# One pipeline of head-group units over both attentions and all batches, with the other work placed in its steps

### Which function is being tuned?

```python
x = L0_attn_x                                         # (4, 1024, 128)
# causal attention block
n = layernorm(x)
q, k, v = n @ Wq + bq, n @ Wk + bk, n @ Wv + bv       # 16 query heads of 8, 4 key heads
o = softmax(where(causal, q @ k.T / sqrt(8), -1e10)) @ v
x = x + layernorm((layernorm(o) * ln_g + ln_b) @ Wo + bo)
# second block: unmasked attention and experts on layernorm(x)
s = layernorm(x)
h = ln(s + attention(s), ln1_g, ln1_b)                # 16 heads of 8, no mask
gates = softmax(h @ gW + gb); w = gates where top 2, else 0
y = sum_e w[e] * (relu(h @ W1[e] + b1[e]) @ W2[e] + b2[e])   # 8 experts, 128 -> 256 -> 128
x = x + layernorm(ln(h + y, ln2_g, ln2_b))
```

### What was edited?

The text of the kernel is rewritten as one sequence of 448 steps over all 32 units of both attentions, interleaved by batch (`ORDER`). Everything else, which is the projections, outputs and experts, is cut into pieces, and `Schedule` gives each piece a step: at most one piece with TensorE work per step before step `LAST - LEAD`, two after it. The row maxima run 22 steps ahead instead of one unit and 5 steps, from the same loaded copy of queries and keys as the scores (one set of `QB`, `KB` with 4 buffers in place of two sets with 2). The probabilities `PR` have 3 buffers instead of 4. The side pieces use the same PSUM banks as the attention: pieces of two banks ("wide") share the two pairs of the scores, pieces of one bank ("narrow") share the three of the row maxima. The values stay in SBUF. Normalisations move from DVE to POOL (DVE keeps the statistics), the root from ACT to a power on POOL; so do the residuals' additions, the gains, the split of the queries and that of the maxima. The maxima of a unit are transposed by one matmul, not eight, and pass through DRAM. The loops over units are written out.

```diff
@@ constants and the two plans @@
-LEAD = 5
-RING = 3
-MEANWHILE = 8
-PRING = 4
-TSLOT = 4
...
-class Plan:
...
+WIDE, NARROW = 2, 3
+AC = 4
+NARROW_BANK = 5
+LEAD = 22
+QRING, VRING, PRING = 4, 3, 3
+OPENING = 14
+ORDER = [(a, b, g) for a, b, gs in
+         ((0, 0, range(4)), (0, 1, range(4)), (0, 2, range(3)), (1, 0, range(4)), (0, 2, range(3, 4)),
+          (1, 1, range(4)), (0, 3, range(4)), (1, 2, range(4)), (1, 3, range(4))) for g in gs]
+PREPS = [(0, 0), (0, 1), (0, 2), (1, 0), (1, 1), (0, 3), (1, 2), (1, 3)]
+OUTS = [(0, 0), (0, 1), (1, 0), (0, 2), (1, 1), (0, 3), (1, 2), (1, 3)]
...
+AT = []
+for u_, (a_, _, _) in enumerate(ORDER):
+    BASE.append(len(AT))
+    AT += [(u_, s_) for s_ in range(len(STEPS[a_]))]
+LAST = len(AT)
+ROWS_END = [BASE[u] + len(STEPS[ORDER[u][0]]) - 1 - LEAD for u in range(len(ORDER))]
...
+class Schedule:
+    def __init__(self):
+        self.side, self.load, self.step = {}, {}, {}
+        done = {}
+        t = self.prep(0, -LEAD - OPENING, False)
+        done[0] = t
+        t = self.prep(1, -LEAD + 1)
+        t = self.prep(2, t)
+        outs_end = 0
+        for a, b in OUTS:
+            t = max(outs_end, batch_end(a, b) + 3)
+            if a == 0:
+                t = self.out(b, t)
+                outs_end = t + 4
+                j = PREPS.index((1, b))
+                self.prep(j, t + 4)
+                if j == 4:
+                    self.prep(5, batch_end(0, 2) - 6)
+            else:
+                outs_end = self.front(b, t)
+        end = 0
+        for b in range(B):
+            end = self.experts(b, end)
+        self.end = max(self.side) + 1
+        for t in self.side:
+            self.side[t].sort(key=lambda piece: self.rank[piece])
+    rank = {}
+    def put(self, piece, t, heavy=True):
+        if heavy:
+            while self.load.get(t, 0) >= (1 if t < LAST - LEAD else 2):
+                t += 1
+            self.load[t] = self.load.get(t, 0) + 1
+        self.side.setdefault(t, []).append(piece)
+        self.step[piece] = t
+        self.rank[piece] = len(self.rank)
+        return t
+    def prep(self, j, t, apart=True):
+        gap = lambda k: k if apart else 1
+        self.put(("prep", j, "ln"), t, False)
+        t = self.put(("prep", j, "xt"), t + gap(4))
+        t = self.put(("prep", j, "q", 0), t + gap(2))
+        t = self.put(("prep", j, "q", 1), t + 1)
+        t = self.put(("prep", j, "k", 0), t + 1)
+        t = self.put(("prep", j, "k", 1), t + 1)
+        self.put(("prep", j, "second"), t + gap(3), False)
+        t = self.put(("prep", j, "v", 0), t + 1)
+        t = self.put(("prep", j, "v", 1), t + 1)
+        return self.put(("prep", j, "store"), t + gap(4), False)
...
+    def experts(self, b, t):
+        t = max(t, self.step[("moe", b, "ft")] + 2)
+        pieces = []
+        for m in range(NC * E + 1):
+            for f in range(2):
+                if m < NC * E:
+                    pieces.append(("H", m, f))
+                if m and not f and m % E == 1:
+                    pieces.append(("b", m // E))
+                if m:
+                    pieces.append(("S", m - 1, f))
+        for piece in pieces:
+            if piece[0] == "b":
+                t = max(t, self.step[("moe", b, "wt")] + 2)
+                if b:
+                    t = max(t, self.step[("moe", b - 1, "put", piece[1])] + 2)
+            elif piece == ("S", 0, 0):
+                t = max(t, self.step[("moe", b, "b", 0)] + 1)
+            t = self.put(("moe", b, *piece), t)
+            if piece[0] == "S" and piece[1] % E == E - 1 and piece[2]:
+                c = piece[1] // E
+                self.put(("moe", b, "ln5", c), t, False)
+                self.put(("moe", b, "ln6", c), t + 5, False)
+                self.put(("moe", b, "put", c), t + 8, False)
...
@@ buffers @@
-        QS = [sb(f"QS{p}", [P, 2, N], BF16) for p in range(2)]
-        KS = [sb(f"KS{p}", [P, 2, N], BF16) for p in range(2)]
-        QR = [sb(f"QR{p}", [P, 2, N], BF16) for p in range(2)]
-        KR = [sb(f"KR{p}", [P, 2, N], BF16) for p in range(2)]
+        QB = [sb(f"Q{k}", [P, 2, N], BF16) for k in range(QRING)]
+        KB = [sb(f"K{k}", [P, 2, N], BF16) for k in range(QRING)]
+        PR = [sb(f"PR{k}", [P, HG, CH]) for k in range(PRING)]
+        mrow = sb("mrow", [NT * 4 * MROWS, P], BF16)
...
@@ PE: the loop over all steps @@
+            for t in range(FIRST, END):
+                for u in range(len(ORDER)):
+                    if ROWS_END[u] + 2 == t:
+                        maxima(u)
+                rows = -LEAD <= t < LAST - LEAD
+                if t == -LEAD:
+                    pe.wait_ge(halves_ready, 64)
+                if rows:
+                    row_pair(t, 0)
+                if -1 <= t < LAST - 1:
+                    scores(t + 1, 0)
+                    scores(t + 1, 1)
+                if rows:
+                    row_pair(t, 2)
+                for piece in side(t):
+                    if piece[0] == "prep":
+                        project(piece)
+                    else:
+                        outputs(piece)
+                        experts(piece)
+                if 1 <= t <= LAST:
+                    values(t - 1)
...
@@ DVE: the loop over all steps @@
+            for t in range(FIRST, END):
+                for u in range(len(ORDER)):
+                    if ROWS_END[u] + 2 == t:
+                        maxima(u)
+                if -LEAD <= t < LAST - LEAD:
+                    u, s = AT[t + LEAD]
+                    for r in range(4):
+                        row_max(u, 4 * s + r)
...
@@ ACT: the loop over all steps @@
+            for t in range(FIRST, END + 1):
+                if 0 <= t < LAST:
+                    exps(t, 0)
+                    exps(t, 1)
+                if 2 <= t <= LAST + 1 and chunk_end(*AT[t - 2]):
+                    copy_outputs(t - 2)
...
@@ GpSimd: the normalisation (before: on VectorE with the root on ScalarE), and the three-way split of the maxima @@
+            def normalise(piece, dst, src, tiles):
+                no = ln_no[piece]
+                pool.wait_ge(stats_ready, no + 1)
+                st, of = bnst[no % 2], slice(tiles.start, tiles.stop)
+                mean_e, sq_e, mean_o, sq_o = (st[:, of, k] for k in (1, 2, 4, 5))
+                G.tensor_tensor(nmean[:, of], mean_e, mean_o, ALU.add)
+                G.tensor_tensor(dif[:, of], mean_e, mean_o, ALU.subtract)
+                ch.link(G.tensor_tensor(var[:, of], sq_e, sq_o, ALU.add))
+                G.tensor_tensor(dif[:, of], dif[:, of], dif[:, of], ALU.mult)
+                G.tensor_scalar(nmean[:, of], nmean[:, of], -0.5, 0.0, ALU.mult, ALU.add)
+                ch.link(G.tensor_scalar(var[:, of], var[:, of], 1.0 / D, EPS, ALU.mult, ALU.add))
+                ch.link(G.tensor_scalar(dif[:, of], dif[:, of], 0.25, 0.0, ALU.mult, ALU.add))
+                ch.link(G.tensor_tensor(var[:, of], var[:, of], dif[:, of], ALU.add))
+                ch.link(G.tensor_tensor(rstd[:, of], var[:, of], mhalf[:, of], ALU.pow))
+                for t in tiles:
+                    ins = G.tensor_scalar(dst[:, t * D:(t + 1) * D], src[:, t * D:(t + 1) * D], nmean[:, t:t + 1],
+                                          rstd[:, t:t + 1], ALU.add, ALU.mult)
+                return ins
...
```

More of the change, by code:

```diff
@@ new lines, with steps_of @@
+WIDE, NARROW = 2, 3
[9 more added lines that the diff above has]
+OUTS = [(0, 0), (0, 1), (1, 0), (0, 2), (1, 1), (0, 3), (1, 2), (1, 3)]
+def steps_of(a):
+    return [(c, kt) for c in range(NC) for kt in range(NT) if a == 1 or kt * P < (c + 1) * CH]
@@ new lines, in rows_of @@
+def rows_of(a):
+    out = []
+    for qt in range(NT):
+        for half in range(NC):
+            width = min(CH, (qt + 1) * P - half * CH) if a == 0 else CH
+            if width > 0:
+                out += [(qt, half, width, g, hp) for g in range(2) for hp in range(2)]
+    return out
+STEPS = [steps_of(a) for a in range(2)]
+ROWSOF = [rows_of(a) for a in range(2)]
+BASE = []
+AT = []
+for u_, (a_, _, _) in enumerate(ORDER):
+    BASE.append(len(AT))
+    AT += [(u_, s_) for s_ in range(len(STEPS[a_]))]
@@ new lines, with side @@
+PLAN = Schedule()
+FIRST, END = -LEAD - OPENING, max(PLAN.end, LAST + 8)
+def side(t):
+    return PLAN.side.get(t, ())
+wide_no, narrow_no, ln_no = {}, {}, {}
+WIDE_PIECES = {"xt", "q", "k", "yt", "ft", "H"}
+NARROW_PIECES = {"v", "l", "o", "w", "lg", "wt", "b", "S"}
+for t_ in range(FIRST, END):
+    for u_ in range(len(ORDER)):
+        if ROWS_END[u_] + 2 == t_:
+            narrow_no[("max", u_)] = len(narrow_no)
+    if -LEAD <= t_ < LAST - LEAD:
+        u_, s_ = AT[t_ + LEAD]
+        for r_ in range(4):
+            narrow_no[("row", u_, 4 * s_ + r_)] = len(narrow_no)
+    if -1 <= t_ < LAST - 1:
+        for g_ in range(2):
+            wide_no[("T", t_ + 1, g_)] = len(wide_no)
+    for piece_ in side(t_):
+        if piece_[2] in WIDE_PIECES:
+            wide_no[piece_] = len(wide_no)
```

(156 more changed lines are left out.)

1411 lines of the change are left out of this document (606 added, 805 removed).

### What did one profiled run look like?

How to read it: one execution, slowest core, us unless ns; L and a number is a source line. 1 busy time by engine, 2 the same in 40 slices (tenths; PEclk the granted TensorE clock), 3 DMA queues, 4 the chain that set the end, 5 groups by cost and what they waited for, 6 DMA issues and landing times.

```text
span 1719.1 us, 33296 instructions
## 1 busy us (share of the span) xinstructions
PE 1488.3 (87%) x11520; PEld 621.7 (36%) x11520; DVE 1387.0 (81%) x3053; ACT 1002.7 (58%) x1211; POOL 42.3 (2%) x32
## 2 busy tenths in 40 slices
PE   4478999999999745499999999999999998999997
PEld 2223343434444324112222222222222224777775
DVE  4487888888888477599999999999999953657686
ACT  3315666666666733207777777777777786444342
POOL 2200000000000000200000000000000000000000
PEclk8658999999999877659999999999999999999999
DMA  5954424242423123912222222222222201000000
GB/s 110 228 142 101 88 47 88 45 88 45 87 45 76 26 44 89 260 46 43 45 45 45 45 45 44 47 53 43 51 47 46 48 15 32 1 14 13 1 13 25
DMA packets 134586, 103.74 MB, mean 60 GB/s; under 512 B 80616, under 2 KB 93808, under 8 KB 134512
## 3 DMA queue, kind: packets, MB, share of 16 engines
q1 hardware_dynamic: 134512, 102.76, 29.0%
HBM read 65.04 MB, written 36.70 MB: 59 GB/s over the span
## 4 chain that ended last, share of the span: by engine, by line
PE 55%; DVE 28%; issue 6%; SPq 5%; ACT 4%; DMA 2%; DVEq 0%; ACTq 0%
DVE mx L760 19%; PE PS L695 19%; PE PS L639 14%; PE PS L1171 6%; PE PS L1160 6%; ACT PR L821 3%; PE PS L676 2%; PE PS L349 2%; PE PS L648 2%; SPq L851 1%; DMA KR<-k_st 1%; DVE bnst L289 1%; DVE nat L316 1%; SPq L913 1%; PE PS L531 1%
## 5 line engine op out<-in xcount | busy, mean ns | idle before, releaser
L760 DVE TENSOR_REDUCE mx<-PS 128x1 f32<-128x512 f32 (+3 forms) x1792 | 1013.0, 626 | 55.3 <-PE PS L648 34.7
L821 ACT ACTIVATE PR<-PS 128x1024 f32<-128x1024 f32 (+3 forms) x896 | 787.0, 932 | 404.6 <-PE PS L676 237.3
L639 PE MATMUL PS<-KR,QR 48*128 48x512 bf16 (+3 forms) x1792 | 537.3, 382 | 110.8 <-DVE mx L760 43.6
L695 PE MATMUL PS<-PR,VS 128*32 128x512 f32 (+3 forms) x3584 | 443.9, 568 | 0.2 <-ACT OS L828 0.2
L639 PEld LDWEIGHTS PS<-KR,QR 48*128 48x128 bf16 x1792 | 138.5, 94 | 664.1 <-DVE mx L760 580.3
L676 PE MATMUL PS<-QS,KS 51*128 51x512 bf16 (+3 forms) x1792 | 286.4, 363 | 12.5 <-ACT PR L821 10.3
L1098 ACT ACTIVATE PR<-PS,b 128x512 f32<-128x512 f32 x128 | 88.0, 687 | 124.8 <-PE PS L1160 123.7
L1034 DVE SCALAR_TENSOR_TENSOR PR<-PS,wt,PR 128x128 f32<-128x128 f32 x256 | 72.1, 345 | 81.4 <-PE PS L1171 80.1
L1171 PEld LDWEIGHTS PS<-w,PR 128*128 128x128 f32 x1024 | 125.8, 194 | 31.2 <-issue 31.2
L1171 PE MATMUL PS<-w,PR 128*128 128x128 f32 x1024 | 125.8, 277 | 0.0
L676 PEld LDWEIGHTS PS<-QS,KS 51*128 51x128 bf16 x1792 | 91.2, 96 | 84.1 <-ACT PR L821 45.7
(11 more groups left out here) (147 smaller groups left out, 893.4 us busy)
## 6 DMA issues: line engine op xcount, KB each, us to landing
QR<-q_st SPq DMA_DIRECT2D x64, 192.0 KB, 5.4
KR<-k_st SPq DMA_DIRECT2D x64, 192.0 KB, 6.3
QS<-q_st SPq DMA_DIRECT2D x64, 192.0 KB, 3.4
KS<-k_st SPq DMA_DIRECT2D x64, 192.0 KB, 4.5
q_st<-part SPq DMA_DIRECT2D x24, 256.0 KB, 4.6
k_st<-part SPq DMA_DIRECT2D x24, 256.0 KB, 4.4
q_st<-PR SPq DMA_DIRECT2D x24, 256.0 KB, 4.4
k_st<-PR SPq DMA_DIRECT2D x24, 256.0 KB, 4.1
```

The costliest lines, as they stand in the source:

```text
L639: ins = nc.tensor.matmul(PS[:, banks_of[hp], 0:width], QR[vp][rows, g, qt * P:(qt + 1) * P], KR[vp][rows, g, half * CH:half * CH + width], ...
L695: ins = nc.tensor.matmul(PS[32 * h:32 * h + 32, AC, off:CH], VS[p][:, kt, 9 * h:9 * h + 32], PR[s % PRING][:, h, off:CH], start=kt == 0, s ...
L760: nc.vector.tensor_reduce(mx[vp][:, qt, 2 * hp + g, half:half + 1], PS[:, RB + x % RING, 0:width], AX.X, ALU.max, negate=True).then_inc(S[ ...
L821: nc.scalar.activation(PR[s % PRING][:, 2 * g:2 * g + 2, off:CH], PS[:, TB + 2 * g:TB + 2 * g + 2, off:CH], ACT.Exp).then_inc(signal, 1)
```

### How long did it take before?

| | us |
|---|---|
| median of 3 runs (lowest, highest) | 1725.38 (1722.42, 1727.91) |
| the profiled execution, its own time | 1720.83 |
| its span in the profile | 1719.1 |

### Did it help?

New time over old: 1.0136, so slower.

The changed kernel takes 1749.58 us (1746.66 to 1749.89), the kernel before 1725.38 us. The ratio is 1.0136, with a 95% interval of 1.0105 to 1.0167: slower by 24 us, or 1.4%. That is clear of the noise but under 2%, and counts as "same" in the classes by which the prediction gives its chances. The profiled execution spans 1744.6 us.

A forecast was written before the change was run, and what follows sets the result against it. It expected PE about 91% busy at full clock, leaving little more to win. Opening 95, attention steps 1155, projections and outputs 40, experts 150 and the end 110 summed to 1550 us, range 1470 to 1630.

The forecast's parts named there:

- the attention steps: Both attentions: 234 steps at 2.63 us are 615, the last 22 some 40, 192 causal steps 500; 1155 us in the sum.
- the opening: Ahead of the attention steps: one batch's projection at 50 us, then 22 steps of maxima alone, about 45 us; 95 us.
- the tail: After the last step: the last batch's outputs, gate, experts and final normalisations on POOL, about 110 us.
- the pieces are added to that: Side work in the attention steps: adds 40 us for projections and outputs and 150 us for experts.
- three batches of experts: Experts inside the attention steps: PE about 67 us a batch, 200 us, of which about 50 are hidden.
- PE's idle 8%: PE's free time in the attention steps, claimed to hide about 50 us of the experts' 200 us.
- the sum: Whole kernel: 95 + 1155 + 40 + 150 + 110 = 1550 us.
- The last 22 steps: End of the attention steps, without maxima: some 40 us.
- The engines' shares: Attention steps before the change: PE 92% and DVE 81% busy in the causal stretch, PE 92% and DVE 98% unmasked.
- The rival: Pieces sharing score and maxima banks make engines wait in turn: 0.5 us in 426 steps, 213 us, 1763 us; slower 0.06.
- What could be won around the attentions: Stretches ahead of the first attention, between the two, and the experts: about 145, 165 and 320 us.
- The plain steps: Attention steps before pieces are added: 2.63 us each from the unmasked attention, an estimated 2.6 us for causal ones.

### Why was the prediction wrong?

The prediction was 1550 us, in a range of 1470 to 1630, with 93% for faster. The measured time is 1749.58 us against 1725.38 before. Of the 200 us between forecast and measurement 152 lie in the attention steps (1497 us against 1155 for the steps, 40 for projections and outputs and 150 for experts), 21 in the opening and 21 in the tail.

**The main cause of the outcome.** The side work (projections, outputs, experts) shares the PSUM banks of the attention, two pairs for the scores and three single banks for the row maxima, and every claim is made in TensorE's fixed order. Each piece that is put into a step thereby puts a reader's time into TensorE's cycle: two row maxima on VectorE (1.29 us) ahead of a second expert product, an exponential on ScalarE (1.03 us) ahead of a first one. A step without a piece takes 2.33 us (causal) or 2.49 us, one with an expert product 3.85 us, though the product is only 1.1 us of matmuls. It is shown from both sides. With 144 of the expert pieces at full size but formed in a bank that a row tile had already claimed, the step fell to 3.15 us and the kernel to 1677.15 us, 2.9% under the kernel before. With the banks kept and under half of the matmul time left, the step still took 3.2 us (one run). Of the 1.36 us by which an expert piece lengthened its step in the median, 0.70 went when the banks went; 0.66 remained, so that 0.4 us of the piece's 1.1 us of work was then hidden. The two are not independent: with the banks kept, cutting 0.6 to 0.7 us of matmuls shortened the step by 0.65, which is all of it. What the shared banks do is put the piece's work and a reader's time in series. In the total these 144 pieces cost 72 us through the banks (1749.58 less 1677.15), three times the 24 us by which the change was slower.

That run moved the pieces within the step as well. In another run the pieces on the maxima's banks kept their banks and stood in nearly the same place, between the second and third row tile, and second products came to 3.29 us a step: for them it is where a piece's turn among the claims falls that costs, not that it has a bank. That the other 119 steps with pieces lose as much is an estimate: 263 steps at 0.50 us (72 over 144) are 132 us, and 1750 less 132 is 1618 us.

**The step that failed: "the pieces are added to that", at 190 us.** The prediction took 448 steps at about their old pace, 1155 us, and added what the pieces' matmuls cost PE, 40 us for projections and outputs and 200 for three batches of experts, less 50 that PE's idle 8% was to hide. For waits through the shared banks the sum had nothing. At the mean pace of the units without pieces the 448 steps would be 192 at 2.44 and 256 at 2.49 us, 1106 us; they took 1497 us, so the pieces cost about 391 us, not 190. The term left at nothing is the larger part, by the estimate above 132 us. The work was mis-sized too: between the first and the last exponential the matmuls of the experts' two products keep PE busy 215 us, near the 200 forecast, but those of all other pieces 99 us, not 40; each of the 24 half projections of queries and keys behind step 0, for one, takes 1.16 us, as much as a first expert product. With 50 us hidden, as forecast, 215 + 99 - 50 + 132 are 396 us, close to the 391. The last 22 steps, priced at 40 us without maxima, carried two pieces each and took 4.33 us in the median, about 90 us.

**The engines' shares misled.** It was read from busy shares (PE 92%, DVE 98%) that more matmuls would fill TensorE's gaps. In the window with a piece in each step (1300 to 1362 us of the changed kernel) PE is 90% busy, DVE 74%, ACT 60%: each waits for another in turn, and the fullest engine does not set the pace. Where the pieces claimed no banks, the chain of a step was PE's work alone, 3.15 us.

**The rival was right in kind.** The prediction's strongest way to the other side was just this, that the pieces make PE wait on the shared banks; it was priced at 0.5 us in each of 426 steps, 1763 us. Measured were 0.50 (by the total) to 0.70 us (by the median) in the expert steps. Slower was given a chance of 6% and the same 1%, with no row that spoke against the rival: the order of claims can be written down from the diff. On the three single banks a step claims four for the row tiles and one for the piece, so the piece's bank is the one that the second row tile of the same step holds.

**What was right.** The gap of 161 us between the attentions went, and the tail fell from 278 to 131 us (predicted: about 110). The opening took 116 us, not 95. What could be won around the attentions was read too large, as about 145, 165 and 320 us; from exponential to exponential it is 124.5, 161.2 and 278.3, 66 us less in all, though the sum itself does not use these. The plain steps were a little shorter than the 2.6 and 2.63 us of the forecast: 2.44 and 2.49 in the mean of whole units. For the causal ones that is no gain of the change, the kernel before has 2.43; 2.6 was an estimate where the trace of the kernel before could have been read. The unmasked ones did fall, from 2.62. Their median step is 2.49 in both kernels, but in the kernel before three of the 16 steps of a unit took 2.96, 3.75 and 2.80 us; there DVE had copies of the maxima and their three-way split, about 1.4 us a unit (0.68 and four of 0.19), of which the change leaves DVE a copy of 0.22 and moves the rest to GpSimd. Over all steps the sum was 49 us too high here (1155 less 1106), and the pieces took more than that.

**What moving the pieces within a step showed.** With the product with the values ahead of the pieces, the kernel took 1738.77 us, 11 us less: the piece stopped waiting, and the next step's tile waited for the piece's own reader (addition 0.61 us and maximum 0.61 us, or relu 0.70 us). With the pieces on the maxima's banks between the second and third row tile, on TensorE and VectorE alike, the step with a second product fell from 3.86 to 3.29 us and the kernel to 1719.16 us, 0.9961 (0.9938 to 0.9985) of the kernel before. What counts, as far as these runs show, is the distance, in PE's own work, between a bank's last claim, its reader and its next claim, on both sides of the piece. A place that does the same for pieces on the score banks was not tried.

The Trainium skill, in "Perfetto Trace Analysis", section "Matmuls", says that independent matmul groups should rotate through different PSUM banks so that the reading of one overlaps the next group's matmuls. The trace agrees and adds a condition: the pieces here do rotate, through two pairs and three single banks, and with five claims a step on the three the rotation alone left the readers in the chain, at a price of 0.70 us of a median step.

**What the medians leave out.** Ahead of step 426, 23 steps took longer than 4.6 us; together they lie 48 us above 3.8 us a step, and the two longest are not waits for a shared bank. Twice, in steps of 9.32 us at 713 and 979 us of the changed kernel, PE waited for the three-way split of a unit's maxima, which stands on GpSimd behind a normalisation of eight tiles (3.46 us) and its gain and shift (2.34 us each): 11.5 us of waiting in two places. In steps of 8.72 us at 1023 us and 7.07 us at 1458 us the choice of the two experts, over 4 us of small operations on DVE, stood ahead of the row maxima. In the kernel before, the outputs and the choice of experts stood outside the attentions. No run took this part of the cost away.

**Still open.** The one-sided moves, with pieces put behind the product with the values, gave 20 us for the pieces on the score banks and a slower kernel for those on the maxima's banks (1765.44 us). They are settled only by step medians; each total is one run.

### What carries over to other kernels?

Before side work is woven into a saturated loop, write down the order of claims on every buffer that it shares, and for each claim who must have read the buffer and how much of the issuing engine's own work lies between. If that work is shorter than the reader's time, expect a wait in every such step, however idle the engines look. Here a piece in the middle of the claims was cheaper than one at their end, for the pieces on the maxima's banks. To test the price of the link, form the piece in a buffer already claimed, so that its work stays and its claim goes; and cut the work with the claims kept, since the two need not add up.

### What did the runs show of the hardware?

TensorE's clock stayed at the lower of its two levels (1.2 GHz) far into busy work. In the changed kernel PE was 19% busy from 30 to 60 us; it was then 91% and 81% busy over the next 60 us and was granted 0.50 throughout. The columns are: stretch and its length in us, busy us (instructions) of PE, its weight loads, DVE, ACT and POOL, then granted clock, DMA share and GB/s.

```profile
30.00:60.00 30.00, 5.60 (x43) 2.24 (x43) 7.22 (x23) 1.58 (x2) 7.72 (x12) 0.56 0.75 203
60.00:90.00 30.00, 27.18 (x99) 9.71 (x99) 19.39 (x37) 8.05 (x11) 9.23 (x17) 0.50 0.21 51
90.00:120.00 30.00, 24.33 (x135) 10.92 (x135) 22.50 (x54) 3.56 (x4) 10.95 (x20) 0.50 0.47 133
120.00:160.00 40.00, 36.28 (x378) 15.33 (x377) 29.53 (x58) 27.89 (x40) 9.72 (x10) 0.97 0.34 101
```

A matmul of a half projection (128x512) took 1.14 us in the mean there, against 0.64 to 0.69 between the first and the last exponential, where the clock is at the upper level. The opening gained only 8 us although it holds two batches' projections in place of four; the clock is one reason, and how much of it is the clock was not measured. On GpSimd the power that replaces root and reciprocal is a long operation for its size, 1365 ns in the mean for at most 128x8 elements, and a 128x128 normalisation takes 447 ns, where the kernel before took 343 on DVE:

```profile
L920 POOL TENSOR_TENSOR rstd<-var,mhalf 128x8 f32<-128x8 f32 (+1 forms) x36 | 49.1, 1365 | 2.8
L922 POOL TENSOR_SCALAR Y<-Y,nmean,rstd 128x128 f32<-128x128 f32 x64 | 27.6, 447 | 0.9
```

In the chain of waits from 1300 to 1309 us, two usual expert steps, GpSimd does not appear; it does in the two steps of 9.32 us named above, and in the chain of the last 144 us the power is 2.6% and the normalisations of the experts' input and output 2.4% each.
